# Expert attention's router: token sums from 32 accumulated matmuls of the residual rows instead of a normalising pass

## The diff under test

The first normalising pass is left out. With m and r the mean and rstd of a token, the sum over tokens of (x - m) r is the sum of x r less the sum of m r. The new tile spread holds 32 blocks of 32 columns, in block b all zero but column b, which holds r of utterance b. One chain of 32 matmuls adds up into one PSUM tile of 32 rows by 256 columns, with block b as weights and the rows of utterance b as the moving side. One more matmul gives the sums of m r, VectorE subtracts them, and two transposes bring the result into the layout that the gates read. The transposes of the second pass, now the only pass, count their semaphores from zero.

```diff
+        spread = s.sb("spread", [P, B * B])
+        shift = s.sb("shift", [P, B])
+        shift_sum = s.sb("shift_sum", [B, 1])
+        pooled_rows = s.sb("pooled_rows", [B, D])
...
             def _(pool):
+                pool.memset(spread[:, :], 0.0).then_inc(spread_clear, 1)
                 pool.memset(restart[:, :, :], 1.0).then_inc(restart_ready, 1)
...
             def _(act):
                 act.wait_ge(w_loaded, 16 * LOADS)
-                act.wait_ge(n.turned, B)
-                act.activation(pooled[:, :, :], a.ps_s[:, 1, 0:DC * B], ACT.Copy).then_inc(pooled_ready, 1)
+                act.wait_ge(rows_turned, 1)
+                act.activation(pooled[:, :, :], a.ps_t[:, 0, 0:DC * B], ACT.Copy).then_inc(pooled_ready, 1)
...
-                norm_group_act(act, n, G, a.ps_o)
+                norm_group_act(act, n, 0, a.ps_o)
...
             def _(pe):
                 pe.wait_ge(w_loaded, 16 * LOADS)
                 pe.wait_ge(restart_ready, 3)
-                with pe.Fori(0, G) as g:
-                    for u in range(GU):
-                        b = GU * g + u
-                        pe.wait_ge(n.normed, b + 1)
-                        for c in range(DC):
-                            mm = pe.matmul(a.ps_s[:, 1, bass.ds(c * B + b, 1)], n.xn[0:T, u, c * P:(c + 1) * P], one[0:T, :],
-                                           start=True, stop=True, skip_group_check=True)
-                        mm.then_inc(n.turned, 1)
+                pe.wait_ge(spread_ready, 2)
+                for b in range(B):
+                    mm = pe.matmul(a.ps_s[0:B, 1, 0:D], spread[0:T, b * B:(b + 1) * B], hidden[0:T, b, :], start=(b == 0),
+                                   stop=(b == B - 1))
+                mm.then_inc(pool_done, 1)
+                pe.matmul(a.ps_s[0:B, 0, 0:1], shift[0:T, :], one[0:T, :], start=True, stop=True).then_inc(pool_done, 1)
+                pe.wait_ge(rows_ready, 2)
+                for c in range(DC):
+                    mm = pe.transpose(a.ps_t[:, 0, c * B:(c + 1) * B], pooled_rows[:, c * P:(c + 1) * P], ident[0:B, 0:B])
+                mm.then_inc(rows_turned, 1)
                 pe.wait_ge(pooled_ready, 1)
...
-                norm_group_pe(pe, n, G, a.ps_o, ident)
+                norm_group_pe(pe, n, 0, a.ps_o, ident)
...
             def _(dve):
                 attention_constants_dve(dve, a, ident)
                 norm_statistics_dve(dve, n, hidden, 1e-5)
-                with dve.Fori(0, G) as g:
-                    norm_group_dve(dve, n, g, hidden)
+                dve.wait_ge(spread_clear, 1)
+                dve.tensor_copy(spread[0:T, 0:B * B:B + 1], n.rstd[0:T, :]).then_inc(spread_ready, 1)
+                dve.tensor_tensor(shift[0:T, :], n.rstd[0:T, :], n.mean[0:T, :], ALU.mult).then_inc(spread_ready, 1)
+                dve.wait_ge(pool_done, 2)
+                dve.tensor_copy(shift_sum[:, :], a.ps_s[0:B, 0, 0:1]).then_inc(rows_ready, 1)
+                dve.wait_ge(rows_ready, 1)
+                dve.tensor_scalar(pooled_rows[:, :], a.ps_s[0:B, 1, 0:D], shift_sum[:, :], None, ALU.subtract).then_inc(rows_ready, 1)
                 dve.wait_ge(w_loaded, 16 * LOADS)
```

More of the change, by code:

```diff
@@ L2564, in expert_attention @@
         a.ranks_ready = s.sem("ranks_ready")
+        spread_clear, spread_ready, pool_done, rows_ready, rows_turned = (
+            s.sem(k) for k in ("spread_clear", "spread_ready", "pool_done", "rows_ready", "rows_turned"))
         written = s.sem("written")
@@ L2625, in group @@
                         act.wait_ge(a.v_done, GU * (g + 1))
-                        norm_group_act(act, n, g + (G + 1), a.ps_o)
+                        norm_group_act(act, n, g + 1, a.ps_o)
                 over_groups(act, group)
@@ L2680, in group @@
                     if not last:
-                        norm_group_pe(pe, n, g + (G + 1), a.ps_o, ident)
+                        norm_group_pe(pe, n, g + 1, a.ps_o, ident)
                     pe.wait_ge(ranks_in, 3 * g + 3)
@@ L2733, in _ @@
                 base = steps.base
-                norm_group_dve(dve, n, 0, hidden, 1)
+                norm_group_dve(dve, n, 0, hidden)
                 def group(g, last):
                     if not last:
-                        norm_group_dve(dve, n, g + 1, hidden, 1)
+                        norm_group_dve(dve, n, g + 1, hidden)
                     for u in range(GU):
```

## What the kernel has to compute

```python
# x: (32, 93, 256)
xn = (x - mean(x)) / sqrt(var(x) + 1e-5)        # over the 256 channels
pooled = xn.mean(axis=1)                        # over the 93 tokens: (32, 256)
h = relu(pooled @ gw1.T + gb1)                  # (32, 64)
score = h @ gw2 + gb2                           # (32, 8), two of eight experts are kept
gate = softmax of score over the two kept
# then queries, keys, values and output from xn, each with the experts' low-rank terms times gate
```

## The kernel as it stood

| what | value |
|---|---|
| median of 3 runs | 3825.11 us |
| lowest and highest run | 3815.5 and 3831.59 us |
| the profiled execution's own time | 3827.18 us |
| its span, first to last instruction | 3825.4 us |
| mean granted TensorE clock | 0.861 of full speed |
| busy: TensorE, VectorE, ScalarE, GpSimd | 78%, 59%, 37%, 38% |

### One profiled run, no edit

How to read it: one execution, slowest core, us unless ns; L and a number is a source line. 1 busy time by engine, 2 the same in 40 slices (tenths; PEclk the granted TensorE clock), 3 DMA queues, 4 the chain that set the end, 5 groups by cost and what they waited for, 6 DMA issues and landing times. The chain is left out here.

```text
span 3825.4 us, 58325 instructions
## 1 busy us (share of the span) xinstructions
PE 2968.2 (78%) x17655; PEld 2000.9 (52%) x17656; DVE 2269.1 (59%) x3804; ACT 1432.6 (37%) x2628; POOL 1445.6 (38%) x1137
## 2 busy tenths in 40 slices
PE   7589943549974899995069994787788887579999
PEld 3347732327753577774058982343344443265677
DVE  0347876226853378886423435789888888721565
ACT  1124420014421255553134432555555545313343
POOL 0106730006730266661832220556556565400221
PEclk9698976768997899996579996888889888779899
DMA  1000001760003000002511114112122221100000
GB/s 50 13 0 0 0 3 34 99 80 0 0 12 97 0 1 0 0 0 81 144 51 47 50 40 118 49 48 57 49 57 57 49 56 49 41 1 0 7 12 13
DMA packets 239758, 140.19 MB, mean 37 GB/s; under 512 B 169121, under 2 KB 212323, under 8 KB 239664
## 3 DMA queue, kind: packets, MB, share of 16 engines
q1 hardware_dynamic: 226000, 120.84, 13.4%
q0 software_dynamic: 12192, 14.43, 1.3%
q10 hardware_dynamic: 1472, 3.85, 0.3%
HBM read 103.54 MB, written 35.44 MB: 36 GB/s over the span
## 5 line engine op out<-in xcount | busy, mean ns | idle before, releaser
L2183 POOL TENSOR_TENSOR ssm_dBx<-ssm_du,ssm_bc_wide 128x1488 f32<-128x1488 f32 x128 | 426.8, 3339 | 198.5 <-DVE ssm_state L2495 197.1
L2495 DVE TENSOR_TENSOR_SCAN ssm_state<-ssm_dA,ssm_dBx 128x372 f32<-128x372 f32 x512 | 434.6, 911 | 100.8 <-ACT ssm_dA L2279 84.3
L2369 PE MATMUL ssm_y<-ssm_hC,top_ident 128*128 128x512 f32 (+1 forms) x768 | 404.1, 669 | 97.2 <-DVE ssm_hC L2500 89.9
L2279 ACT ACTIVATE ssm_dA<-ssm_delta,ssm_decay 128x368 f32<-128x368 f32 x512 | 276.6, 564 | 207.2 <-DVE ssm_state L2495 196.0
L2369 PEld LDWEIGHTS ssm_y<-ssm_hC,top_ident 128*128 128x128 f32 x768 | 157.3, 215 | 308.5 <-issue 167.5
L501 POOL TENSOR_TENSOR dattn_soft<-dattn_soft,dattn_negmax 93x744 f32<-93x744 f32 x128 | 182.3, 1425 | 150.9 <-DVE dattn_negmax L669 150.8
L2500 DVE TENSOR_TENSOR ssm_hC<-ssm_state,ssm_c_wide 128x1488 f32<-128x1488 f32 x128 | 218.1, 1704 | 5.1
L558 PE MATMUL dattn_outputs<-dattn_v,dattn_probs 93*93 (+1 forms) x2048 | 197.6, 252 | 0.0
L491 POOL TENSOR_TENSOR eattn_k<-eattn_k_all,eattn_only 128x372 f32<-128x372 f32 x64 | 51.6, 807 | 370.7 <-ACT eattn_k_all L810 188.4
L558 PEld LDWEIGHTS dattn_outputs<-dattn_v,dattn_probs 93*93 93x93 f32 x2048 | 187.9, 169 | 0.1
L1871 POOL DMA_INDIRECT moe_back<-tiles_y,tiles_home x62 | 69.2, 1116 | 282.1 <-DVE tiles_y L1965 264.0
(11 more groups left out here) (502 smaller groups left out, 7127.4 us busy)
## 6 DMA issues: line engine op xcount, KB each, us to landing
ssm_bc_wide<-bc_rows SPq DMA_DIRECT2D x128, 372.0 KB, 4.3
route_stage<-in_L_ffn_W SPq DMA_DIRECT2D x32, 512.0 KB, 4.3
qkv_rows<-rattn_rows SPq DMA_DIRECT2D x32, 288.0 KB, 3.0
rattn_heads<-qkv_rows SPq DMA_DIRECT2D x96, 96.0 KB, 3.5
moe_sent<-top_blank SPq DMA_DIRECT2D x1, 8060.0 KB, 26.9
tiles_x_in<-moe_sent SPq DMA_DIRECT2D x31, 260.0 KB, 2.7
ssm_state<-moe_back SPq DMA_DIRECT2D x32, 160.0 KB
tok_frames<-in_frames ACTq DMA_DIRECT2D x8, 376.0 KB, 8.2
```

The costliest lines, as they stand in the source:

```text
L2183: pool.tensor_tensor(dBx[:, k % 2, :, :], du[:, :, :], bc_wide[:, q % BUFS, 0, k % 2, :].unsqueeze(1).broadcast_to([P, CC, GT]), ALU.mult) ...
L2279: act.activation(by_utterance(dA[:, ring(k, c), 0:GT])[:, :, 1:], by_utterance(delta[:, c, :])[:, :, 1:], ACT.Exp, scale=decay[:, c, k:k + ...
L2369: mm = pe.matmul(ps_y[:, at], ident[:, :], hC[:, k % 2, :, :].rearrange("p c t -> p (c t)")[:, at], start=(k == 0), stop=(k == N - 1), ski ...
L2495: dve.tensor_tensor_scan(state[:, k % 2, c, :], dA[:, ring(k, c), 0:GT], dBx[:, k % 2, c, :], 0.0, ALU.mult, ALU.add).then_inc(scanned, 1)
```

## On the chip

Change in run time: -0.23%.

| | before | after |
|---|---|---|
| median | 3820.61 us | 3812.86 us |
| lowest to highest, 20 runs each | 3810.32 to 3832.66 us | 3806.6 to 3819.61 us |
| ratio after to before, 95% interval | | 0.9977, 0.9968 to 0.9987 |
| the profiled execution: its time and its span | 3827.18, 3825.4 us | 3812.42, 3810.7 us |

The ratio is a gain of 0.23%, or 8.8 us of 3820.61, with an interval of 5.0 to 12.2 us.

A forecast was written before the change was run, and what follows sets the result against it. The prediction took the router's serial wait as the bound: 1.2 us before the chain, 15.7 us in it and 1.8 us behind, in sum 18.6 us for 35.1 us, gain 16.5 us, giving 3809 us, range 3797 to 3820 us.

The forecast's parts named there:

- the eight rounds on xn: Router, between rstd and the pooled sums: eight normalise-and-sum rounds of about 4.3 us on one buffer, 35 us, would go.
- a chain of 64 matmul instructions: Router, replacing the rounds: 64 instructions with 256 columns, 13.8 us at the full clock, about 15.7 us with the slow start.
- nothing runs beside the router: Router: every later step waits for the gates, so time saved ahead of the pooled sums, 16.5 us, comes off the end.
- the small steps around the chain: Router: 1.2 us from rstd to the first matmul, and 1.8 us for subtraction, transposes and copy behind the chain.
- the clock rises in the chain: Router's chain: clock leaves 0.50 after about 3.7 us of dense work, half of that lost, so about 15.7 us.

## Looking back

### Why the gain was half of what was forecast

The forecast was 3809 us, a gain of 16.5 us, from this sum: the eight rounds on xn go, a chain of 64 matmul instructions comes, and the clock rises about 3.7 us into it. Measured were 3812.86 us and a gain of 8.8 us (5.0 to 12.2). Leaving out the rounds did shorten the way from the end of rstd to the sums on ScalarE, but only from 35.1 to 30.1 us, for the chain ran at the lower clock throughout.

**Right: nothing runs beside the router.** The forecast took it that what is saved ahead of the sums comes off the end. Call the time from the start of rstd to the first projection the stage; the change made it 5.07 us shorter. With the chain's matmuls over all 128 rows, it was 17.5 us shorter than before and the kernel 16.4 us (11.8 to 21.0); with work put ahead of the chain it was 9.9 us longer and the kernel 3.8 us slower (0 to 7.6). The end follows the stage in both directions, though less than in full where it was longer, for a reason that the runs don't show.

**Right: the small steps around the chain.** From rstd to the first matmul 1.2 us were put, and it was 1.26 us; for subtraction, transposes and copy 1.8 us were put, and from the end of the chain to the end of ScalarE's copy it was 1.55 us.

**Wrong: the clock rises in the chain.** The forecast took the 3.7 us from the start of the projections, and put the chain at 15.7 us. The clock did not rise at all: 0.50 over the whole chain, which took 27.48 us, 11.8 us more than the forecast's term. Of the gain of 16.5 us, 5.07 us were left in the stage. What was left out is the shape: projections fill 128 rows of the array, and the chain fills 93, one for each token.

**Luck: how near the time came.** The stage and the first projections behind it won 4.2 us (5.07 less 0.85) instead of 16.5, but 3812.86 us is only 4 us above the forecast. The kernel before had a median of 3820.61 us in the 20 runs, 4.5 us under the 3825.11 us from which the forecast counted down, and about half of the measured 8.8 us lies outside the stage. Neither was foreseen.

**The main cause is those 93 rows.** With the chain's matmuls extended to 128 rows, by zeros against zeros and nothing else changed in the chain, the granted clock rose from 0.50 to 1.00 after 3 us, the chain took 15.44 us instead of 27.48, and the kernel ran at 0.9957 of the time before (0.9945 to 0.9969). Three other reasons were tried with the rows left at 93, and the clock stayed at 0.50 through the whole chain in each: weights of 128 columns instead of 32 (27.65 us), weights without zeros (27.48 us), and dense work ahead of the chain in place of a long idle (27.5 us, behind 34 us of work that stayed at 0.50 too). With 128 rows, widening the weights to 128 columns changed nothing more (15.5 us). So the chain stayed low in all four profiles with 93 rows and rose in both with 128. No number of rows between the two was tried. Every chain that followed 34.8 us of idle time, with 93 rows or 128, began at 0.50. It rose to 1.00 in the chains over 128 rows; nearly 62 us of almost gapless matmuls over 93 rows did not bring that about.

**Not settled.** The stage accounts for 5.07 us, less 0.85 us that the first projections lost because the clock rose later in them. That leaves 4.2 us, which is just under the lower end of the measured 5.0 to 12.2 us. What the remaining gain is, if it is more than chance, the runs don't show. A part of attention that the change doesn't touch took 251.5 us in two profiles and about 256 us in five, by how long the clock stayed low at its start (the last part of this document says when it rose), and this may fall out differently in the two sets of runs. It wasn't tried whether the old router's low clock had the same cause as the new one's.

### What to carry to other kernels

Before you price a matmul stretch at the full clock, look for a stretch of the same trace that came out of a low clock with the same number of rows; the number of rows was what counted here, and a rise seen under 128 rows was no witness for 93. Where a contraction is short of 128 rows and starts from the low clock, filling the rest with zeros is worth a try: here it cost one memset of 6.92 us on GpSimd at the start of the kernel, while the first layer still waited for its loads, and took 12 us from the chain. And where a profile's total moves by more than the stage you changed, follow the start times through the untouched code before you credit the change.

### What the runs showed that I had not expected

- Rows that hold only zeros were enough: 35 rows of zeros against zeros took the chain from 0.50 throughout to 1.00 after 3 us. The matmul's length at a given clock did not depend on the rows (at 0.50 it was 27.48 / 64 = 0.43 us from one instruction to the next with 93 rows, and 0.43 us with 128 rows in the first 3 us).
- The same traces already held a warning. An earlier attention layer works for some 40 us without a gap on matmuls over 64 and 93 rows, and the clock stays at 0.50 until its first output projection, whose weights fill 128 rows and 93 columns. The matmul and the windows around it, in the kernel before (in a window the third figure from the end is the granted clock):

```profile
1353.85 1.93 PE L580 MATMUL dattn_general<-dattn_w_out,dattn_ctxT 128*93 128x256 f32 x4
```

```profile
1312.00:1353.80 41.80, 41.39 (x210) 31.58 (x211) 19.57 (x33) 13.33 (x24) 18.70 (x19) 0.50 0.00 1
1353.80:1356.20 2.40, 2.40 (x8) 1.30 (x9) 0.00 (x0) 0.28 (x1) 1.03 (x2) 0.50 0.01 3
1356.20:1358.00 1.80, 1.80 (x19) 1.25 (x16) 1.07 (x2) 0.32 (x1) 0.00 (x0) 0.99 0.00 0
```

- That layer shows the same in all seven profiles: the rise comes 2.2 to 2.6 us after the first matmul over 128 rows. Of the 28 attention stretches (four layers, seven profiles), 24 rise 1.9 to 3.8 us after it. The other four rise earlier, two of them in the last layer, with the change and with the weights without zeros, where attention took 251.5 us. So short rows don't exclude a rise, and what brought those four about, these runs don't show. All this is read from the traces; no run changed the rows of these layers. Once up, the clock stayed at 1.00 for over 200 us of attention's mix of 64, 93 and 128 rows (in the kernel before from 1358 to 1558 us, and in the last layer from 3574 to 3816 us).
- The load of 32 weight columns took 177 ns at the low clock, with 93 rows and with 128. With 93 rows and 128 columns it took 337 ns.
